# Turning x in another unit and another PSUM bank in a block-local attention layer, with seven buffers for the turned probabilities

**Profiler page.** The page is one execution under the profiler, slowest core; times in us unless marked ns, Lnnn a source line. Parts: engine busy times, 40 slices in busy tenths (PEclk is TensorE's granted clock), DMA queues, the critical chain, the costliest instruction groups (busy, mean ns, idle before and its releaser), DMA issues. The chain is left out here.

```text
span 2184.5 us, 77480 instructions
## 1 busy us (share of the span) xinstructions
PE 2061.1 (94%) x30286; PEld 1587.9 (73%) x30286; DVE 1878.2 (86%) x4646; ACT 1922.7 (88%) x4210; POOL 1398.9 (64%) x1455
## 2 busy tenths in 40 slices
PE   5999979999999999999999999999999999979999
PEld 3666657777777778777777778787777878746666
DVE  7999967989888799998879989998899999857776
ACT  5899958999999899999989999998899999859997
POOL 2444535777777677777767777776787777722221
PEclk9999989999999999999999999999999999989999
DMA  7888837999999899999999999999999999949998
GB/s 209 154 156 153 159 60 123 175 165 176 169 171 176 133 173 170 174 174 168 170 142 162 170 175 173 174 176 151 152 172 176 171 173 173 164 83 176 179 179 181
DMA packets 1341581, 355.54 MB, mean 163 GB/s; under 512 B 1321760, under 2 KB 1340192, under 8 KB 1341216
## 3 DMA queue, kind: packets, MB, share of 16 engines
q1 hardware_dynamic: 1341216, 350.59, 100.5%
HBM read 14.68 MB, written 8.39 MB: 11 GB/s over the span
## 5 line engine op out<-in xcount | busy, mean ns | idle before, releaser
L1013 POOL TENSOR_TENSOR probs_split<-probs,probs_split 128x512 f16<-128x512 f32 (+1 forms) x1026 | 1155.5, 1129 | 390.4 <-ACT probs_split L1303 272.8
L1355 DVE CUSTOM_DVE_ANT_0 probs<-score_ps,mask,neg_qk_scale 128x512 f32<-128x512 f32 (+1 forms) x1028 | 730.5, 723 | 44.8 <-PE score_ps L1125 44.8
L1287 ACT ACTIVATE probs<-probs,minus_max 128x512 f32<-128x512 f32 (+1 forms) x1027 | 717.2, 698 | 19.5 <-DVE minus_max L1355 14.1
L1147 PEld LDWEIGHTS y_ps<-v_parts,probsT 128*128 128x128 f16 x11904 | 464.5, 98 | 70.8 <-DMA probsT<-probs_split 4.8
L1147 PE MATMUL y_ps<-v_parts,probsT 128*128 128x64 f16 x11904 | 513.7, 193 | 2.2 <-DMA probsT<-probs_split 1.9
L1303 ACT ACTIVATE probs_split<-probs 128x512 f16<-128x512 f32 (+1 forms) x770 | 470.3, 611 | 14.6 <-DMA probsT<-probs_split 6.6
L1122 PE MATMUL score_ps<-k_parts,q_parts 64*128 64x384 f16 (+3 forms) x2604 | 379.2, 286 | 8.1 <-DVE k_parts L1347 2.7
L1125 PE MATMUL score_ps<-k_parts,q_parts 64*128 64x384 f16 (+3 forms) x2604 | 379.3, 286 | 0.0
L1122 PEld LDWEIGHTS score_ps<-k_parts,q_parts 64*128 64x128 f16 x2604 | 197.9, 94 | 115.1 <-DVE minus_max L1355 30.6
L1054 PE MATMUL item_ps<-wo_split,yT_parts 128*128 128x256 f16 x1560 | 215.1, 275 | 39.6 <-DVE yT_parts L1347 35.1
L1054 PE MATMUL item_ps<-b_xT,wk_split 128*128 128x128 f16 x3168 | 221.5, 220 | 1.9 <-DVE v_parts L1347 1.5
(11 more groups left out here) (172 smaller groups left out, 3476.2 us busy)
## 6 DMA issues: line engine op xcount, KB each, us to landing
probsT<-probs_split SPq DMA_TRANSPOSE x1025, 3.9
out_x<-x_resident SPq DMA_DIRECT2D x64, 128.0 KB, 2.0
x_resident<-in_L_attn_x SPq DMA_DIRECT2D x56, 128.0 KB, 2.6
h_a<-in_L_ffn_w_up SPq DMA_DIRECT2D x1, 1024.0 KB, 6.1
scratch_a<-in_L_ffn_w_down SPq DMA_DIRECT2D x1, 1024.0 KB, 8.2
x_resident<-in_L_attn_x SPq DMA_DIRECT2D x2, 512.0 KB, 9.6
raw_q_a<-in_L_attn_Wq SPq DMA_DIRECT2D x1, 1024.0 KB, 11.9
raw_k_a<-in_L_attn_Wk SPq DMA_DIRECT2D x1, 1024.0 KB, 11.9
```

The costliest lines, as they stand in the source:

```text
L1013: nc.gpsimd.tensor_tensor(parts_of[ring(at, v)][:, LO, low_columns(place_of(at, v))], probs[v % NBUF][:, cols], parts_of[ring(at, v)][:, H ...
L1147: last = nc.tensor.matmul(out, pt[ring(at, v)][:, low * a + t, :], vr[:, slot, b, h * DH:(h + 1) * DH], start=(n == 0), stop=(n == len(pas ...
L1287: nc.scalar.activation(probs[v % NBUF][:, cols], probs[v % NBUF][:, cols], ACT.Exp, bias=bias[:, j % 2, h:h + 1], scale=-1.0, accum_out=su ...
L1355: nc.vector.tensor_tensor_reduce(out=probs[v % NBUF][:, cols], in0=score_ps[v % NBUF][:, cols], in1=mask_of(at, v), scale=w.neg_qk_scale[: ...
```

**Starting point.**

| | before |
|---|---|
| median of 3 runs | 2181.22 us (2181.15 to 2188.36) |
| the profiled execution: its time, its span | 2186.5 us, 2184.5 us |
| busy TensorE, weight loads, VectorE, ScalarE, GpSimd | 94%, 73%, 86%, 88%, 64% |
| mean granted TensorE clock | 0.991 of full speed |
| DMA: mean rate, moved | 163 GB/s, 355.54 MB |

**Computes.**

```python
# x: (4, 2048, 256); 16 heads of 64; blocks of 128 rows, side groups of 16 rows
x = x + 0.5 * ffn(layernorm(x))
h = layernorm(x)
q, k, v = h @ Wq / 8, h @ Wk, h @ Wv
g = sums of h over groups of 16 rows          # 128 side rows per sequence
side_k, side_v = g @ Wk, g @ Wv
for each block n of 128 rows and each head:
    keys = [k[n-1], k[n], k[n+1], side_k]     # 512 columns, |distance| <= 127 in the first three
    m = max(logits.max(), 0)
    p = exp(logits - m) / (exp(logits - m).sum() + exp(-m))
    y = p @ [v[n-1], v[n], v[n+1], side_v]
x = x + y @ Wo
x = x + 0.5 * ffn(layernorm(x))
```

**Patch.**

`XTR` moves from unit 6 to unit 2 and from the bank `y_ps[1]` to `y_ps[0]`; it waits for the low part of the block before's `YT0`, and the first product with values (`h == 0`) waits for the low part of `XTR`. `YT1` moves from unit 8 to unit 5 and no longer waits for `XTR`. In a unit's list of finished items, those of y come last. `NPARTS`, the number of buffers of split and of turned probabilities, goes from 6 to 7. x has two spare blocks less behind its end, and an index past the end is held at the one that is left.

```diff
-FRONT, BEHIND = 1, 3
+FRONT, BEHIND = 1, 1
...
     def block(self, n):
-        if isinstance(n, int):
-            return self.x[:, FRONT + n, :]
-        return self.x[:, bass.ds(n + FRONT, 1), :].rearrange("p a d -> p (a d)")
+        return self.x[:, FRONT + min(n, NBLK), :]
...
-    V1, Q0, Q1, XTR, YT1, K0, OUTP, K1, YT0, V0 = PLAIN = range(10)
+    V1, XTR, Q0, Q1, YT1, K0, OUTP, K1, YT0, V0 = PLAIN = range(10)
     SK0, SK1, SV0, SV1 = range(10, 14)
-    FIRST_ORDER = [SK1, V1, Q0, Q1, SV1, XTR, YT1, K0, OUTP, K1, YT0, V0]
-    LAST_ORDER = [V1, Q0, Q1, XTR, YT1, K0, SK0, OUTP, K1, YT0, V0, SV0]
+    FIRST_ORDER = [SK1, V1, XTR, Q0, Q1, SV1, YT1, K0, OUTP, K1, YT0, V0]
+    LAST_ORDER = [V1, XTR, Q0, Q1, YT1, K0, SK0, OUTP, K1, YT0, V0, SV0]
...
-    PIECES = [[(V1, 0)], [(V1, 1)], [(Q0, 0)], [(Q0, 1)], [(Q1, 0)], [(Q1, 1)], [(XTR, 0), (OUTP, 0)], [(OUTP, 1)],
-              [(K0, 0), (YT1, 0)], [(K0, 1)], [(OUTP, 2)], [(OUTP, 3)], [(K1, 0)], [(K1, 1)],
+    PIECES = [[(V1, 0)], [(V1, 1)], [(XTR, 0), (Q0, 0)], [(Q0, 1)], [(Q1, 0)], [(Q1, 1), (YT1, 0)], [(OUTP, 0)], [(OUTP, 1)],
+              [(K0, 0)], [(K0, 1)], [(OUTP, 2)], [(OUTP, 3)], [(K1, 0)], [(K1, 1)],
               [(YT0, 0), (V0, 0)], [(V0, 1)]]
-    XTR_SLOT = 6
+    XTR_SLOT = 2
...
-    NPARTS = 6
+    NPARTS = 7
...
                 if kind in TURNS:
-                    return y_ps[int(kind != YT0)], None
+                    return y_ps[int(kind == YT1)], None
...
             side = side_item(at, j, h)
-            return [(j, k) for k, piece in PIECES[h] if piece == N_PIECES[k] - 1] + ([(j, side)] if side else [])
+            done = [(j, k) for k, piece in PIECES[h] if piece == N_PIECES[k] - 1]
+            turned_y = [(n, k) for n, k in done if k in (YT0, YT1)]
+            return [x for x in done if x not in turned_y] + ([(j, side)] if side else []) + turned_y
...
                 if h == 0:
-                    pe.wait_ge(lo_done, at.before(j))
+                    pe.wait_ge(lo_done, at.item(j, XTR) + 1)
...
                 if kind == XTR:
-                    y_done.wait(pe, at.halves + 2 * j - 1)
+                    pe.wait_ge(lo_done, at.item(j - 1, YT0) + 1)
                     turn_x(bank, at.blocks + j + 2)
                     return
...
                 if kind == YT1:
-                    pe.wait_ge(lo_done, at.item(j, XTR) + 1)
                     turn_y(1, at.halves + 2 * j - 1)
                     return
```

**Effect.** New time over old: 0.9964, so close to no change.

| | before | after |
|---|---|---|
| median of 8 runs, same chips | 2181.32 us | 2173.40 us |
| ratio, 95% interval | | 0.9964 (0.9952 to 0.9977) |
| span of the profiled execution | 2184.5 us | 2171.3 us |

The change won 8 us, a third of the 23 us that were forecast; the time lies inside the stated range, near its upper end. The first fence is the head of the page after: shares of busy time hardly move.

The account below looks back on a forecast made before the run. The prediction took TensorE to bound the attention phase; removing its 33 us projection wait, less 8 us of new waits for maxima, gave 25 us less, or 2157 us. It predicted 2158 us, range 2142 to 2182.

Parts of the forecast that it names:

- the 23 us that were forecast: Whole kernel: the gain behind the predicted 2158 us, against 2181.32 us measured before; faster was given 0.68.
- TensorE bounds the attention phase, and only its waits can be won: Attention phase: TensorE is busy 290 of 300 us, ScalarE 272, VectorE 263, so only TensorE's waits can be won.
- The 33 us in front of the output projection go completely: Before the projection's third piece: TensorE's 33.1 us wait for turned y's low part vanishes, as y turns in unit 5.
- 25 us less in sum: Whole kernel: 33 us of projection wait removed minus 8 us of new waits, giving 2157 us.
- About 8 us come back as waits for maxima: Unit 8's second score pair: VectorE's maximum comes later behind moved work, about 0.12 us per block over 63 blocks.
- The seventh buffer gives nothing: Split and turned probabilities: the seventh buffer adds no instructions and is given no gain.
- the forecast's 0.53 us less and 0.12 us back: Per block: 0.53 us of projection wait goes, about 0.12 us returns waiting for VectorE's maximum.

**Why the prediction was right about TensorE's loop and wrong about the time.**

The main cause first: SyncE issues one DMA transpose for each of the 1024 heads, 1.54 us from one to the next with hardly any room between them in the 48 inner blocks (all but the first two and the last two of each sequence). That is some 24.6 us for a block of 16 heads. The blocks took 24.63 us before and 24.54 us after. The change freed time on TensorE, and TensorE then waited for transposed probabilities instead: 20.3 us where it had been 0.2 us. The time fell by 8 us, from 2181.32 to 2173.40 us (ratio 0.9964, 0.9952 to 0.9977), instead of the 23 us of the forecast. It lies inside the forecast's range of 2142 to 2182 us, but not for a reason that the forecast gave.

- **"TensorE bounds the attention phase, and only its waits can be won": the step that failed.** It rested on the table of busy shares (290 of 300 us), in which SyncE does not appear, because issuing is not counted as busy; so the sum had no term for the transposes, and put their pace at nothing without a reason. With half of each transpose left out, the kernel before took 2178.51 us against 2186.68 us for the full one on the same chip (ratio 0.9969), and the changed one took 2151.45 us, 1.6% less than the full kernel before. TensorE's loop and the queue were within 0.1 us per block of each other before the change: a block that no transpose held up took 24.58 us, and 16 issues with the usual 0.093 us between them took 24.57 us on average. The change brought the loop to 24.19 us and left the queue at 24.50 us, and the queue then set the mean. The page before had signs of it: a DMA queue above 100% of the 16 engines' span, and busy tenths of 9 for the DMA engines in nearly every slice of the attention phase:

```profile
DMA  7888837999999899999999999999999999949998
...
q1 hardware_dynamic: 1341216, 350.59, 100.5%
```

- **"The 33 us in front of the output projection go completely": right.** The line is gone from TensorE's waits, and in the block shown the third piece of the projection starts without idle time.
- **"25 us less in sum": right only where the queue is not the floor.** With half of each transpose left out in both kernels, the change was worth 27.1 us. With a delay of three semaphore increments ahead of each transpose in both, it was worth 0.07% (2299.59 and 2297.99 us). In the kernel as it is, the floor let through 8 us. (2181 less 25 is 2156 and not 2157; nothing hangs on it.)
- **"About 8 us come back as waits for maxima": the waits were seen, their price is known only with the rest of the sum.** The forecast let TensorE wait 0.12 us per block for VectorE's maximum of the scores, which comes later behind the moved work. TensorE's idle time for a maximum was 18.8 us (no line before); at the weight loads the same wait rose from 30.3 to 38.5 us. Both overlap other work, and the listed waits do not add up to the time: with half of each transpose left out, the matmuls' waits for y before and for maxima after were 29.7 and 25.9 us, while the time fell by 27 us. The blocks are the better measure: the forecast's 0.53 us less and 0.12 us back make 0.41 us per block, and with half of each transpose left out an inner block went from 24.58 to 24.19 us, 0.39 us less. That confirms the sum, and not each of its two terms.
- **"The seventh buffer gives nothing": right.** It took the queue's own wait for a free buffer from 12.0 to 0.7 us between 400 and 1800 us, yet put alone into the kernel before it gave 0.9991 (0.9978 to 1.0004), and the moves with six buffers gave 0.9966 (0.9949 to 0.9982), as much as the whole change. A buffer more did not make the full queue faster.
- **Where the gain was let through** can be read from the profiled executions, 13 us apart. From the end of the first block to that of the last, 11.8 us were won: 5.7 us in the 48 inner blocks and 6.1 us in those at the starts and ends of the four sequences, where the queue has gaps (in the first and the last block of a sequence a head has six tiles to transpose instead of eight). With half of each transpose left out, the change wins 18.6 us in the same inner blocks and 7.1 us at the ends. So the queue took back two thirds of the gain in the inner blocks and little at the ends. This was read from one execution of each kernel.
- **What stays open** is whether the length of an issue is set by SyncE or by what lies behind it. Half the data shortened an issue only from 1.287 to 1.217 us in the median, which points to a cost that depends little on size; but one issue in five takes 1.6 us or more, and an added delay was partly absorbed inside the issues. These long issues make the floor: 16 issues of 1.287 us with 0.093 us between them would be 22.1 us, less than TensorE's loop. No run here shows what lengthens them.

**What to carry to other kernels.**

The table of busy shares has no line for the engine that issues DMAs: where one transfer is issued for each unit of work, multiply the time from one issue to the next by their number and compare it with the stage's period before any wait on a compute engine is counted as winnable. When two limits lie within a per cent of each other, what is freed on one is worth only the distance to the other; here 25 us became 8. A test for that is to relieve the suspected queue, and to load it, in both kernels, and see whether the change's worth moves: here it was 27.1 us relieved, 8 us as it is, and 1.6 us loaded.

The Trainium skill's page "DMA: Bandwidth & Descriptors", section "Rules for kernel authors", warns that two streams that both transpose can corrupt each other silently when they are in flight together; so a second issuing queue is no simple way off this floor, and no run here tried it.

**What the runs showed of the hardware.**

In this kernel an SBUF-to-SBUF transpose costs its queue a nearly fixed time: 1.287 us of issue in the median for 128x1024 float16 and 1.217 us for 128x512 (1.44 and 1.36 us on average), while the time to landing fell from 4.0 to 2.5 us. The rows of the transposes, 400 to 1800 us, first the kernel before, then the same with half of each transpose left out (issue in ns: least, median, most; then time to landing):

```profile
L987 SPq DMA_TRANSPOSE probsT<-probs_split x905: 1209/1287/3150, 399.2 to 1798.3; - x181
...
DMA to landing us min/median/max: 2.7/4.0/5.7
```

```profile
L994 SPq DMA_TRANSPOSE probsT<-probs_split x909: 1177/1217/2697, 398.8 to 1798.8; - x182
...
DMA to landing us min/median/max: 2.3/2.5/5.3
```

One view misled. In the changed kernel the list of waits of SyncE's queue, 400 to 1800 us, names GpSimd's low parts:

```profile
SPq L987 <- POOL probs_split L1013: 671.8, 744, 2.5
```

By starts and ends, the low part of a head was ready 2.28 us on average before its transpose was issued (1.36 us before the change), and under 0.3 us before it in one head of a thousand; with half of each transpose left out it was half of the heads. So the queue was hardly ever waiting for GpSimd there. A likely reason, not tested: releasers are inferred from a counter that GpSimd raises every 1.5 us, for later heads too.
